# Chunk 0 in two halves at the head of two DMA queues, and later requests moved behind chunk 1

## What was changed

Chunk 0 is loaded as rows 0 to 63 by SyncE's queue and rows 64 to 127 by ScalarE's, each as the first request of its queue, so its semaphore reaches 32 instead of 16. The small table cst goes behind chunk 2. Chunk 4 (SyncE) and the weight tiles K0 and V0 (GpSimd) wait for chunk 1 instead of chunk 0; GpSimd now does `rsqrt_first(0)` ahead of that wait. Chunk 5 (ScalarE) still waits for chunk 1, but stands behind `normalise(0)`. The products of zeros in front of the first transposes go from 44 to 32, those in front of the second from 5 to 12.

```diff
--- before.py
+++ after.py
@@ -176,8 +176,9 @@
         def x_sem(c):
 
             if c < 8:
-                return d_x[c], 16
-            return d_x[(c - 8) % 3], 16 * ((c - 8) // 3 + 2)
+                return d_x[c], 16 if c else 32
+            k = (c - 8) % 3
+            return d_x[k], 16 * ((c - 8) // 3 + (2 if k else 3))
 
         def lnc_of(c):
             return lnc[c % 4] if c < 24 else lnc[c % 2]
@@ -269,11 +270,13 @@
                 e.dma_start(out=out_h[g * 128:(g + 1) * 128, :], in_=x1_of(g)[:]
                             ).then_inc(st_sem(g), 16)
 
-            e.dma_start(out=cst[:], in_=cst_h).then_inc(d_cst, 16)
-            x_load(0)
+
+            e.dma_start(out=x_tile(0)[0:64], in_=x_pre[0:64, :]
+                        ).then_inc(x_sem(0)[0], 16)
             e.dma_start(out=ident[:], in_=id_h).then_inc(d_id, 16)
             x_load(2)
-            e.wait_ge(d_x[0], 16)
+            e.dma_start(out=cst[:], in_=cst_h).then_inc(d_cst, 16)
+            e.wait_ge(d_x[1], 16)
             x_load(4)
             e.wait_ge(d_x[2], 16)
             x_load(6)
@@ -375,9 +378,9 @@
                 for _ in range(count):
                     e.matmul(bank(6), warm[:, 0:128], warm[:], start=True, stop=True)
 
-            zeros(44)
+            zeros(32)
             turn(0)
-            zeros(5)
+            zeros(12)
             turn(1)
             zeros(5)
             turn(2)
@@ -848,15 +851,17 @@
                              in_=turn2_bank(g).rearrange("p (k t) -> p k t", k=8),
                              func=AF.Copy).then_inc(a_ev2, 1)
 
+            e.dma_start(out=x_tile(0)[64:128], in_=x_pre[64:128, :]
+                        ).then_inc(x_sem(0)[0], 16)
             x_load(1)
             x_load(3)
 
             e.wait_ge(v_kc, 1)
             e.activation(out=kc_[:, 1:2], in_=kc_[:, 0:1], func=AF.Exp
                          )
+            normalise(0)
             e.wait_ge(d_x[1], 16)
             x_load(5)
-            normalise(0)
             for c in range(1, 8):
                 normalise(c)
                 if c == 1:
@@ -972,12 +977,12 @@
                 e.dma_start(out=dst[:, m * 1024:(m + 1) * 1024], in_=src[m]
                             ).then_inc(s[m], 16)
 
-            e.wait_ge(d_x[0], 16)
+            rsqrt_first(0)
+            e.wait_ge(d_x[1], 16)
             weights(WK, Wk_h, 0, d_wk)
             weights(WV, Wv_h, 0, d_wv)
-            rsqrt_first(0)
+            rsqrt_first(1)
             weights(WK, Wk_h, 1, d_wk)
-            rsqrt_first(1)
             weights(WV, Wv_h, 1, d_wv)
             rsqrt_first(2)
             e.iota(iota[:], pattern=[[1, 1024]], base=0, channel_multiplier=0,
```

## The computation

```python
def layer(x):                                # _layernorm over the last axis
    a = _layernorm(x)
    r, k, v = sigmoid(a @ Wr.T), a @ Wk.T, a @ Wv.T
    scale = exp(t * log(sigmoid(decay)))     # t: position in the sequence
    state = cumsum(k * v / clip(scale, 1e-10), axis=1) * scale
    x = x + rmsnorm(r * state, ln_w) @ Wo.T
    h = _layernorm(x)
    return x + h @ W.T + b + h @ (up_aux @ (lora_up @ (lora_down @ down_aux)))
```

## Where the time went without the edit

| | before |
|---|---|
| time, median of 3 runs | 449.69 us (449.19 to 452.32) |
| the profiled execution's own time | 448.84 us |
| its span, slowest core | 447.3 us (all cores 446.0 to 447.3) |
| TensorE busy | 434.5 us (97%) |
| VectorE busy | 296.0 us (66%) |
| ScalarE busy | 167.3 us (37%) |
| GpSimd busy | 212.4 us (47%) |
| DMA, mean over the span | 111 GB/s |
| ScalarE, normalise a chunk (L795) | 1238 ns |
| ScalarE, evacuate a chunk (L803) | 1018 ns |

### Profiler output for the unedited kernel

One profiled execution on the slowest core, in us unless ns is written; L12 is line 12 of the kernel. 1 busy time (PEld: TensorE's weight loads), 2 busy tenths in 40 slices (PEclk: granted clock), 3 DMA queues, 4 the chain that ended last, 5 costly groups with the idle time before them and its releaser, 6 DMA issues.

```text
span 447.3 us, 7310 instructions; the slowest of 8 cores (446.0 to 447.3 us)
## 1 busy us (share of the span) xinstructions
PE 434.5 (97%) x2314; PEld 208.5 (47%) x2314; DVE 296.0 (66%) x483; ACT 167.3 (37%) x182; POOL 212.4 (47%) x242
## 2 busy tenths in 40 slices
PE   8899999999999999998999999999999999999996
PEld 3464444445444444444445545455454444444443
DVE  1739564465555789996786766867756556664676
ACT  1885554454443522113523515325152142122330
POOL 1664101166666325564746754566663553655210
PEclk9999999999999999999999999999999999999999
DMA  7989952657785812213114133211214112112014
GB/s 203 238 185 176 225 137 53 158 140 171 184 167 163 261 70 96 91 52 93 49 48 140 33 111 96 94 48 49 94 48 141 47 49 94 46 52 71 29 43 188
DMA packets 15957, 49.58 MB, mean 111 GB/s; under 512 B 2202, under 2 KB 2202, under 8 KB 15920
## 3 DMA queue, kind: packets, MB, share of 16 engines
q1 hardware_dynamic: 9072, 31.51, 21.9%
q0 software_dynamic: 6272, 15.52, 17.3%
q10 hardware_dynamic: 576, 2.10, 1.6%
HBM read 47.32 MB, written 8.39 MB: 125 GB/s over the span
## 4 chain that ended last, share of the span: by engine, by line
PE 86%; DMA 5%; DVE 4%; issue 2%; POOL 1%; ACT 1%; SPq 0%; DVEq 0%; POOLq 0%; ACTq 0%
PE PS L359 55%; PE PS L493 12%; PE PS L513 12%; PE PS L327 3%; DMA XT<-x_pre 2%; DMA XR<-x_pre 2%; PE PS L343 2%; ACT lnc L795 1%; PE PS L351 1%; PE PS L474 1%; DVE bn L593 1%; PE PS L457 1%; DVE bn L594 1%; POOL SQ L947 0%; DVE yT L672 0%
## 5 line engine op out<-in xcount | busy, mean ns | idle before, releaser
L359 PE MATMUL PS<-lnT,WV 128*128 128x512 bf16 x496 | 115.0, 379 | 0.6 <-DVE KP L743 0.6
L359 PE MATMUL PS<-lnT,WK 128*128 128x512 bf16 x496 | 115.1, 379 | 0.0
L829 ACT ACTIVATE TH<-PS 128x512 f32<-128x512 f32 x32 | 19.1, 596 | 166.4 <-PE PS L359 166.4
L359 PEld LDWEIGHTS PS<-lnT,WK 128*128 128x128 bf16 x496 | 47.7, 98 | 59.8 <-issue 4.3
L359 PEld LDWEIGHTS PS<-lnT,WV 128*128 128x128 bf16 x496 | 47.9, 98 | 56.0 <-issue 1.1
L359 PE MATMUL PS<-lnT,WR 128*128 128x512 bf16 x256 | 60.5, 379 | 0.0
L493 PE MATMUL PS<-WO,yT 128*128 128x512 bf16 x256 | 57.8, 379 | 0.0
L513 PE MATMUL PS<-WF,ln2T 128*128 128x512 bf16 x256 | 57.7, 379 | 0.0
L924 POOL TENSOR_TENSOR rs<-ve,kconst 128x1 f32<-128x1 f32 x32 | 17.8, 558 | 68.7 <-DVE ve L598 68.7
L795 ACT ACTIVATE lnc<-XT,nb,rs 128x1024 bf16<-128x1024 f32 x27 | 33.4, 1238 | 43.7 <-POOL nb L927 43.7
L750 DVE TENSOR_TENSOR_SCAN STA<-dec,carry,KP 128x512 f32<-128x512 f32 x32 | 45.1, 1411 | 5.5 <-DVE KP L743 5.5
(11 more groups left out here) (101 smaller groups left out, 486.6 us busy)
## 6 DMA issues: line engine op xcount, KB each, us to landing
XT<-x_own SPq DMA_DIRECT2D x18, 512.0 KB, 5.2
XR<-x_own SPq DMA_DIRECT2D x14, 512.0 KB, 3.8
out<-X SPq DMA_DIRECT2D x14, 512.0 KB, 2.7
XT<-x_pre SPq DMA_DIRECT2D x10, 512.0 KB, 8.4
X<-WfT POOLq DMA_DIRECT2D x8, 512.0 KB, 4.1
WK<-WkT POOLq DMA_DIRECT2D x8, 256.0 KB, 12.0
WV<-WvT POOLq DMA_DIRECT2D x8, 256.0 KB, 12.9
WR<-WrT POOLq DMA_DIRECT2D x8, 256.0 KB, 5.6
```

Source lines behind the costliest of these rows:

```text
L359: ins = e.matmul(psum, W[:, m * 1024 + kc * 128: m * 1024 + (kc + 1) * 128], lnT[:, o:o + 512], start=(kc == 0), stop=(kc == 7))
L829: e.activation(out=TH[i % 2][:], in_=bank(0), func=AF.Tanh, scale=0.5).then_inc(a_th, 1)
```

## A guess before measuring

Bound by TensorE (busy 434.5 of 447.3 us), so only the ramp counts: 1.8 us off, perhaps 2.5 with shorter waits for late chunks, less a little for contended weights, taken as 2.2. Predicted 447.5 us, range 445.3 to 450.0.

## Measured

Change in run time: +0.36%.

The changed kernel took 452.02 us (median of 16 runs, 450.92 to 452.77 and one at 484.53) beside 450.1 us for the kernel before (16 runs). The ratio is 1.0036, interval 1.0022 to 1.0049: slower by about 1.6 us (the medians lie 1.9 apart). The profiled execution took 452.09 us; its cores span 447.1 to 450.5 us, where the kernel before had 446.0 to 447.3. The granted clock averages 0.987 to 0.999 over the span, where it was 0.999 to 1.000. The ratio is the measure of the loss; the two profiled executions lie 3.25 us apart because the one of before happened to be a quick one.

A forecast was written before the change was run, and what follows sets the result against it.

The forecast's parts named there:

- Chunk 0 lands near 5.5 us, its normalisation starts near 9: Start of the ramp: halves at the head of two queues land chunk 0 near 5.5 us instead of 9.4.
- Chunk 2 lands near 9 us, so chunk 6 is asked for some 4 us earlier: Loads in the ramp: chunk 2 no longer shares with chunks 4 and 5; before, it landed at 13.5 us.
- The products of zeros set the first transposes (11.3 us) and those of chunk 1 (15.0 us): TensorE's queue in the ramp: first transposes at 11.3 instead of 14.3 us, second chunk's at 15.0 instead of 16.8.
- Everything behind on ScalarE follows, at its 2.3 us a chunk: ScalarE in the ramp: normalising (1.24 us) and evacuating (1.02 us) later chunks follow the earlier transposes; sum 1.8 us off.
- Chunks 6 and 7 land one to three us earlier, as they are asked for earlier: Late loads of the ramp: both land one to three us earlier, no more; shrinking waits perhaps make the gain 2.5 us.
- Less a little for weights that now arrive under more contention: Weight loads in the ramp: an unsized deduction from the gain of 1.8, perhaps 2.5 us, leaving 2.2.
- The strongest way to the other side: Ramp: K0 and V0 hold up first projections and chunk 3's transposes, chunks 6 and 7 land late; 451 us, no chance of its own.
- Nearly all that is missing lies in the first 31 us: Whole kernel: TensorE is busy 434.5 of 447.3 us, nearly all the rest lies in the ramp, so only that counts.

## Afterwards

### Why the prediction was wrong

It forecast 447.5 us, 2.2 us faster. The kernel became about 1.6 us slower: 452.02 beside 450.1 us, ratio 1.0036 (1.0022 to 1.0049). K0 and V0 below are the first weight tiles of K and V; "dense start" is the first projection of the second block of four chunks, from which TensorE has all it needs. The kernel before and the changed one need the same 416 us from there to the end.

**The main cause.** The DMA engines are full from about 3 us on, and the change brings no byte sooner: the cores had received 5.44 to 5.81 MB by 25 us before and 5.19 to 5.69 MB after. It only changes the order, and V0 lands too late: its load took 13.9 us from request to landing on the slowest core, and its projection started at 23.3 instead of 21.3 us on the median core. TensorE works in order, so the transposes of chunk 4 stood behind it (24.4 for 22.2 us), and all later ones. While TensorE waited its granted clock fell to 0.50, and on the slowest core the work behind V0 then took 5.21 us, where cores at full clock took 3.06. The dense start came at 32.5 instead of 30.4 us on the median core, at 34.4 instead of 30.9 on the slowest.

**What shows it.** With the old numbers of zeros and the new requests the kernel took 452.46 us (1.0051 of the time before), so the loss is in the requests. With only chunks 6 and 7 asked for some 1 to 2 us earlier in the old kernel it took 451.13 us, 1.0027 (1.0011 to 1.0043), and TensorE waited for V0 on five cores, before on none. These two requests alone do it, since their bytes compete with those of V0, which TensorE needs before them. With only those two asked for late again in the changed kernel V0's projection was back at 20.7 us; but the time was not (452.16 us), for VectorE, waiting for chunk 6, could begin with it at 24.2 us on the median core instead of 22.7. So the two requests explain V0's lateness, and not by themselves the whole loss. Which of the other moved requests make chunk 6 late (chunk 5's, 3.5 us later on the median; the second tile of V's, 1.8 us earlier) stays open.

**Chunk 0 lands near 5.5 us, its normalisation starts near 9.** Near: 6.2 and 9.45 us on the slowest core.

**Chunk 2 lands near 9 us, so chunk 6 is asked for some 4 us earlier.** Wrong: chunk 2 landed at 11.6 us on the slowest core (before 13.5), and chunk 6 was asked for 1.9 us earlier.

**The products of zeros set the first transposes (11.3 us) and those of chunk 1 (15.0 us).** Right in the times: 11.1 and 14.3 us on the median core, the second 2.3 us earlier than before, where 1.8 was forecast. On the slowest core the first transposes waited 0.56 us for chunk 0's normalisation, not for the zeros.

**"Everything behind on ScalarE follows, at its 2.3 us a chunk."** This step failed. Chunk 1's transposes are 2.3 us earlier, chunk 2's 1.5 (17.2 for 18.7, medians), chunk 3's none (21.0 for 20.8), chunk 4's 2.3 us later. The chain was read as ScalarE's, since ScalarE was nearly always busy in the kernel before. But TensorE's program holds two weight tiles between the transposes of chunks 2 and 4, and whether they land in time was never priced. That TensorE did not wait for them before said nothing of their slack: moving it 2 us forward needed the weights sooner, and V0's projection could start only 2 us later.

**Chunks 6 and 7 land one to three us earlier, as they are asked for earlier.** Wrong: chunk 6 landed at 23.6 us on the slowest core for 23.3 before. The prediction had named the reason itself (the bytes ahead are the same), and then gave them an advance all the same.

**"Less a little for weights that now arrive under more contention."** This is the term that was mis-sized: it was put at about 0.3 us, and V0's projection started 2.0 us later, against a whole forecast gain of 2.2. The strongest way to the other side (K0 and V0 hold up the first projections, 451 us) was the mechanism that came true, 1 us short of the time.

**"Nearly all that is missing lies in the first 31 us."** Of the 12.8 us for which TensorE was not busy only 5.0 lie there, and 3.8 lie in the last 7. What was built on it held nevertheless: the dense start moves the end one for one.

**What was not foreseen: the clock.** While TensorE waits its granted clock falls to 0.50 (1.2 GHz), and half a projection takes 1.87 for 1.04 us. On the slowest core this is an estimated 2.1 of the 3.5 us by which the dense start is late (5.21 us behind V0, where cores at full clock took 3.06). With the waits filled by more products of zeros the clock stayed at 1.00 and the slowest core's dense start came at 32.6 instead of 34.4 us, though the zeros put V0's projection 0.6 us later still. That kernel took 450.52 us (1.0026, 1.0014 to 1.0038), 1.5 us less by the medians and half a microsecond by the ratios, whose intervals overlap. How the loss divides between the wait and the clock over all runs is open.

**No single request that was moved back mended it.** With K0 and V0 asked for right behind chunk 0 (6.4 us on the slowest core) their waits were nearly gone, and chunk 4 was late instead: 451.10 us. With chunks 6 and 7 late again V0's projection started at 20.7 us and chunk 6 was late: 452.16 us. With the transposes of chunks 3 and 4 moved ahead of the weights those of chunk 5 stood behind V0: 451.14 us. The old order brings both weight tiles in time on all cores and only chunk 6 a little late (VectorE waits up to 1.9 us for it; dense start 29.8 to 30.9 us); the changed one spreads the cores from 31.0 to 34.4, and the slowest sets the time. What the halves of chunk 0 alone are worth was not tried.

### What to carry to other kernels

When the DMA engines are full, a request moved forward is paid for by the transfers in flight beside it. List the transfers of the ramp in the order in which the engine that sets the end needs them, with their slack, and ask for none earlier than its place in that list. An engine that seems to set the pace since it is always busy may be paced by loads that arrive just in time: before its start is moved forward, look up what each of its later steps needs, and when that lands. An in-order queue turns one late tile into a delay of everything behind it, and where the wait also costs the clock, the delay grows on some cores and not on others: compare the cores of one execution to see how much of it is which.

### What the runs showed of the hardware

- A load of 512 KB of float32 weights issued by GpSimd (it lands as 256 KB of bf16) took 13.9 us where chunks 4 to 7 were asked for within 3 us of it (V0 in the changed kernel, slowest core, behind K0 on the same queue); asked for at 7.1 us, ahead of them (kernel with K0 and V0 at chunk 0, its slowest core), it had landed by 18.6 us, in 11.5 us at most.
- Requests on one queue delay those on another: two loads asked for 1.0 and 1.3 us earlier (medians) on SyncE's and ScalarE's queues put off V0's projection, whose weights come on GpSimd's, from 21.3 to 22.8 us (medians), 0.5 of it from a later front; TensorE waited for V0 on five cores instead of none.
- After a stretch in which TensorE was busy for 1.65 of 5 us (15 to 20 us, slowest core) its granted clock was 0.50 from 20 to 25 us. It was 0.61 on the mean of 25 to 30 us, in which it was busy throughout, and 1.00 from 30 to 35 us. With the same waits filled by products of zeros it was 1.00 on all cores from 10 to 35 us.
- The two halves of chunk 0 (64 partitions each, on two queues) landed at 5.1 and 6.2 us, 4.0 and 5.1 us after their requests.
